# Mixture of experts on routed slots in 15 blocks of 128 instead of every expert on every token, down projection in fp32 from weights as they land

### Which function is being tuned?

```python
S, B, D, H, E, K, F = (512, 4, 512, 16, 8, 2, 2048)   # as the layer names them
...
x = _ln(src + attn_out, ln1_g, ln1_b)
tok = x.reshape(-1, d)
logits = tok @ gate_w.T + gate_b
probs = jax.nn.softmax(logits, axis=-1)
topv, topi = jax.lax.top_k(probs, K)
topv = topv / jnp.sum(topv, axis=-1, keepdims=True)
combine = jnp.zeros_like(probs).at[jnp.arange(n_tok)[:, None], topi].set(topv)
moe_out = jnp.zeros_like(tok)
for e in range(E):
    h = jax.nn.relu(tok @ w1[e].T + b1[e]) @ w2[e].T + b2[e]
    moe_out = moe_out + combine[:, e:e + 1] * h
return _ln(x + moe_out, ln2_g, ln2_b)
```

### What was edited?

Two of eight experts are used by each token, so 1024 (token, expert) pairs exist. The new code ranks the pairs of each expert, and gives them slots in 15 blocks of 128: one block for each of the 8 experts, and 7 more that go to the experts with more than 128 pairs; their number is read into registers for the loads. Each block loads the whole of its expert's weights, in 4 steps, so 60 steps of 2 MB replace 32.

- GpSimd builds a one-hot matrix tokens by slots; TensorE gathers the tokens of two blocks with it (`gather`), and scatters a block's weighted result into four accumulators (`scatter`).
- `up` has the tokens as the stationary side and 512 hidden columns of a quarter as the moving side, still with three fp32r products, and adds `b1` as a one-hot product; the result is transposed (`turn`).
- `down` is one plain fp32 product on `w2` as it lies in the landing buffer, of which there are three; `w2` and the hidden values are no longer split.
- A router section on VectorE and TensorE ranks the pairs before the first block, in place of four gate steps that were spread over the first expert.
- The loops over experts become straight code.

The diff, cut to its core (the semaphores' declarations, the path that turns `b1` into rows and most of the router's small steps are left out):

```diff
+MX = MB - ME
+MS = MB * NFB
...
+        PAIRS = -(-MB // 2)
+        U_BANK, T_BANK, Y_BANK, G_BANK = 4, 5, 6, 7
+        G_USES = [(-1, x, 0, f) for x in (0, 1) for f in (0, 1)]
+        for j_ in range(PAIRS):
+            G_USES.append((8 * j_, "slots", 2 * j_, 0))
+            G_USES.append((8 * j_ + 1, "weights", j_, 0))
+            if j_ + 1 < PAIRS:
+                G_USES += [(8 * j_ + 2, 0, j_ + 1, 0), (8 * j_ + 3, 0, j_ + 1, 1)]
+            if 2 * j_ + 1 < MB:
+                G_USES.append((8 * j_ + 4, "slots", 2 * j_ + 1, 0))
+            if j_ + 1 < PAIRS:
+                G_USES += [(8 * j_ + 5, 1, j_ + 1, 0), (8 * j_ + 6, 1, j_ + 1, 1)]
+        G_BY_ACT = [kind in (0, "slots") for _, kind, _, _ in G_USES]
...
+                m.xg = [[sb(f"block_in{j}_{x}", [P, KC, 2 * P], F32R, stack=part) for x in ("hi", "lo")] for j in range(2)]
+                m.whi = [sb(f"w{j}_hi", [P, 2, FB * D], F32R, stack=part) for j in range(1)]
+                m.wlo = [sb(f"w{j}_lo", [P, 2, FB * D], F32R, stack=part) for j in range(1)]
...
+                m.raw2 = sb("raw2", [P, FB * D], stack=part)
+                m.h = sb("hidden_T", [P, 2, FB * P], stack=part)
+                m.hot = sb("slots", [P, 2, NT, 2 * P], F32R, stack=part)
+                m.hot2 = sb("slots_second", [P, NT, P], stack=part)
...
+            def weights(j, n):
+                i, q = divmod(n, NFB)
+                e = experts[i]
+                at_ = slice(e, e + 1) if i < ME else bass.ds(e, 1)
+                k = n % (2 + j)
+                if n >= 2 + j:
...
+                if n + 2 == ME * NFB:
+                    sp.wait_ge(s["experts"], 1)
+                    for i in range(MX):
+                        experts.append(sp.value_load(m.ei[0:1, i:i + 1], min_val=0, max_val=ME - 1))
+                if n + 2 < MS:
+                    weights(0, n + 2)
+                weights(1, n)
...
+                j, o = i // 2, i % 2
+                if j >= 2 and o == 0:
+                    pool.wait_ge(s["g_full"], g_index("slots", 2 * j - 3) + 1)
+                dst = m.hot[:, j % 2, :, o * P:(o + 1) * P]
+                for k in range(2):
+                    for t in range(NT):
+                        z = pool.tensor_scalar(dst[:, t, :] if k == 0 else m.hot2[:, t, :], m.lane[:],
+                                               m.lat[:, i, k * NT + t:k * NT + t + 1], None, ALU.is_equal)
+                    z.then_inc(s["hot"], 1)
...
+            def upper(j, n):
+                act.wait_ge(s[f"raw{j}_{n % 2}"], 16 * (n // 2 + 1))
+                if n >= 2:
+                    act.wait_ge(s[("up_full", "down_full")[j]], n - 1)
+                act.activation(m.whi[j][:, n % 2, :], m.raw[j][:, n % 2, :], ACT.Copy).then_inc(s[f"w{j + 1}_hi"], 1)
...
+                act.wait_ge(s["down_full"], NFB * (i + 1))
+                act.wait_ge(s["w_slots"], i // 2 + 1)
+                if i:
+                    act.wait_ge(s["scattered"], i)
+                act.activation(m.y[0][:], PB[:, Y_BANK, :], ACT.Copy, scale=m.ws[:, i:i + 1]).then_inc(s["y_hi"], 1)
+            for n in range(MS + 3):
+                for u, (step, *_) in enumerate(G_USES):
+                    if step == n - 1 and step >= 0 and G_BY_ACT[u]:
+                        gathered(u)
+                if n >= 6 and (n - 6) % NFB == 0:
+                    blocks_out((n - 6) // NFB)
+                if n + 1 < MS:
+                    upper(0, n + 1)
+                if n < MS:
+                    act.wait_ge(s["up_full"], n + 1)
+                    if n >= 2:
+                        act.wait_ge(s["turned"], n - 1)
+                    act.activation(m.hid[:, n % 2, :], PB[:, U_BANK, :], ACT.Relu).then_inc(s["up_out"], 1)
+                if 1 <= n <= MS:
+                    act.wait_ge(s["turned"], n)
+                    if n >= 3:
+                        act.wait_ge(s["down_full"], n - 2)
+                    act.activation(m.h[:, (n - 1) % 2, :], PB[:, T_BANK, :], ACT.Copy).then_inc(s["h_done"], 1)
             post_sd(act, m, 1)
...
+            pe.wait_ge(s["gate_chain"], GATE_STEPS)
+            for t in range(NT + 1):
+                for i in range(min(t + 1, NT)):
+                    last = pe.matmul(PB[:, Y_BANK, t * ME:(t + 1) * ME], m.before[:] if i == t else m.gones[:],
+                                     m.both[:, i, :], start=(i == 0), stop=(i == min(t, NT - 1)))
...
+            def gather(u):
+                step, kind, j, f = G_USES[u]
+                if u >= 4:
+                    pe.wait_ge(s[g_out(u - 1)[0]], g_out(u - 1)[1])
+                z = g_bank(u)
+                if kind == "slots":
+                    for t in range(NT):
+                        last = pe.transpose(PB[:, z, t * P:(t + 1) * P],
+                                            m.hot[:, j // 2 % 2, t, j % 2 * P:(j % 2 + 1) * P].bitcast(F32), ident[:])
+                elif kind == "weights":
+                    for o in range(blocks_of(j)):
+                        for t in range(NT):
+                            last = pe.matmul(PB[:, z, o * ME:(o + 1) * ME], m.hot[:, j % 2, t, o * P:(o + 1) * P].bitcast(F32),
+                                             m.comb[:, t, :], start=(t == 0), stop=(t == NT - 1))
+                else:
+                    w = blocks_of(j) * P
+                    pe.wait_ge(s["hot"], 3 * (2 * j + blocks_of(j)))
+                    for k in range(2):
+                        for t in range(NT):
+                            at_ = (2 * f + k) * P
+                            last = pe.matmul(PB[:, z, k * 2 * P:k * 2 * P + w], m.x[kind][:, t, at_:at_ + P],
+                                             m.hot[:, j % 2, t, 0:w], start=(t == 0), stop=(t == NT - 1))
+                last.then_inc(s["g_full"], 1)
+            for u in range(4):
+                gather(u)
...
+            def up(n):
+                i, q = divmod(n, NFB)
+                j, o = divmod(i, 2)
+                pe.wait_ge(s["w1_lo"], n + 1)
+                if q == 0:
+                    if o == 0:
+                        for x in (0, 1):
+                            pe.wait_ge(s[("g_act", "g_dve")[x]], g_out(g_index(x, j, 1))[1])
+                    pe.wait_ge(s["bias_on"], i + 1)
+                if n == 0:
+                    pe.wait_ge(s["b1_split"], 3)
+                if n:
+                    pe.wait_ge(s["up_out"], n)
+                pe.matmul(PB[:, U_BANK, :], m.bsel[0:64, i % 2, :], m.b1s[:, q * FB * P:(q + 1) * FB * P], start=True, stop=False)
+                for k in range(KC):
+                    for x, w in ((0, m.whi), (1, m.whi), (0, m.wlo)):
+                        last = pe.matmul(PB[:, U_BANK, :], m.xg[j % 2][x][:, k, o * P:(o + 1) * P],
+                                         w[0][:, n % 2, k * FB * P:(k + 1) * FB * P], start=False,
+                                         stop=(k == KC - 1 and w is m.wlo))
+                last.then_inc(s["up_full"], 1)
+            def turn(n):
+                pe.wait_ge(s["up_out"], n + 1)
+                if n:
+                    pe.wait_ge(s["h_done"], n)
+                for c in range(FB):
+                    last = pe.transpose(PB[:, T_BANK, c * P:(c + 1) * P], m.hid[:, n % 2, c * P:(c + 1) * P], ident[:])
+                last.then_inc(s["turned"], 1)
+            def down(n):
+                i, q = divmod(n, NFB)
+                pe.wait_ge(s["h_done"], n + 1)
+                pe.wait_ge(s[f"raw1_{n % 3}"], 16 * (n // 3 + 1))
+                if q == 0 and i:
+                    pe.wait_ge(s["y_lo"], i)
+                w = m.raw[1][:, n % 3, :] if n % 3 < 2 else m.raw2[:]
+                for c in range(FB):
+                    last = pe.matmul(PB[:, Y_BANK, :], m.h[:, n % 2, c * P:(c + 1) * P], w[:, c * D:(c + 1) * D],
+                                     start=(q == 0 and c == 0), stop=(q == NFB - 1 and c == FB - 1))
+                last.then_inc(s["down_full"], 1)
+            def scatter(i):
+                pe.wait_ge(s["y_lo"], i + 1)
+                pe.wait_ge(s["g_act"], g_out(g_index("slots", i))[1])
                 for t in range(NT):
-                    pe.transpose(PB[0:ME, 0, t * P:(t + 1) * P], m.comb[:, t, :], ident[:]).then_inc(s["ct_full"], 1)
...
-                for k in range(KC):
-                    for w, x in ((m.whi, 0), (m.wlo, 0), (m.whi, 1)):
-                        at_ = k * FB * P + c * P
-                        last = pe.matmul(PB[:, c % 4, :], w[0][:, f % 2, at_:at_ + P], m.t1T[x][:, k, :],
-                                         start=(n == 0), stop=(n == 3 * KC - 1))
-                        n += 1
...
-                    if first and not (isinstance(e, int) and e == 0):
-                        pe.wait_ge(s["e_added"], e * NT + (t - NT + 1))
-                    for n, (x, w) in enumerate(((m.hh, m.whi), (m.hl, m.whi), (m.hh, m.wlo))):
```

(226 more changed lines are left out.)

223 lines of the change are left out of this document (105 added, 118 removed).

### Where does the old version spend its time?

How to read it: one execution, slowest core, us unless ns; L and a number is a source line. 1 busy time by engine, 2 the same in 40 slices (tenths; PEclk the granted TensorE clock), 3 DMA queues, 4 the chain that set the end, 5 groups by cost and what they waited for, 6 DMA issues and landing times.

```text
span 3325.5 us, 49166 instructions
## 1 busy us (share of the span) xinstructions
PE 3060.1 (92%) x19957; PEld 2317.8 (70%) x19957; DVE 1460.0 (44%) x2269; ACT 1396.7 (42%) x2007; POOL 261.3 (8%) x178
## 2 busy tenths in 40 slices
PE   8999999999976979999999999977686999999997
PEld 6787777877754758888887887432232778888886
DVE  3432343234365533234433443679917443333333
ACT  3654565446443134344443443344324443444342
POOL 1000000000000010000000000058720000000000
PEclk9999999999988989999999999988899999999999
DMA  3100110010022030011100100200030222222220
GB/s 134 41 31 11 41 41 31 11 41 14 1 97 71 33 131 26 16 41 41 41 11 31 41 14 1 82 26 0 0 122 0 101 77 101 101 99 78 100 101 13
DMA packets 46293, 165.55 MB, mean 50 GB/s; under 512 B 7944, under 2 KB 8456, under 8 KB 39600
## 3 DMA queue, kind: packets, MB, share of 16 engines
q1 hardware_dynamic: 46128, 163.06, 14.0%
HBM read 160.95 MB, written 2.10 MB: 49 GB/s over the span
## 4 chain that ended last, share of the span: by engine, by line
PE 77%; DVE 12%; issue 5%; ACT 5%; DMA 1%; POOL 0%; DVEq 0%; SPq 0%; ACTq 0%; POOLq 0%
PE banks L492 17%; PE banks L480 14%; PE banks L2033 11%; PE banks L2048 11%; PE banks L500 5%; PE banks L535 4%; DVE banks L1684 3%; PE banks L860 2%; PE banks L550 2%; PE banks L1134 1%; DVE E_weighed L1693 1%; DVE A_ctx_lo L637 1%; PE banks L1177 1%; PE banks L438 1%; PE banks L605 1%
## 5 line engine op out<-in xcount | busy, mean ns | idle before, releaser
L666 DVE TENSOR_REDUCE A_maxima<-A_probs 128x1 f32<-128x402 f32 (+1 forms) x192 | 128.5, 704 | 417.5 <-ACT A_probs L329 415.8
L664 DVE CUSTOM_DVE_ANT_0 D_probs<-banks,D_score_bias 128x402 f32<-128x402 f32 (+1 forms) x192 | 131.4, 712 | 384.2 <-PE banks L500 298.2
L1891 ACT ACTIVATE F_hidden<-banks,F_b 128x512 f32<-128x512 f32 x128 | 88.3, 690 | 424.0 <-PE banks L2033 424.0
L2201 DVE TENSOR_TENSOR F_hidden_lo<-F_hidden,F_hidden_hi 128x512 fp32r<-128x512 f32 x128 | 88.4, 691 | 393.7 <-ACT F_hidden_hi L1897 393.7
L1596 PE MATMUL banks<-E_weighed,ident 128*128 128x512 f32 x256 | 145.5, 719 | 69.5 <-POOL E_weighed L1446 51.2
L2033 PE MATMUL banks<-F_tok_T_hi,F_w_hi 128*128 128x512 f32 x512 | 203.2, 397 | 0.0
L2033 PE MATMUL banks<-F_tok_T_hi,F_w_lo 128*128 128x512 f32 x512 | 202.9, 396 | 0.0
L2033 PE MATMUL banks<-F_tok_T_lo,F_w_hi 128*128 128x512 f32 x512 | 202.7, 396 | 0.0
L2048 PE MATMUL banks<-F_w_hi,F_hidden_lo 128*128 128x512 f32 x512 | 200.6, 392 | 0.0
L2048 PE MATMUL banks<-F_w_hi,F_hidden_hi 128*128 128x512 f32 x512 | 199.8, 390 | 0.0
L2048 PE MATMUL banks<-F_w_lo,F_hidden_hi 128*128 128x512 f32 x512 | 199.2, 389 | 0.0
(11 more groups left out here) (360 smaller groups left out, 6613.2 us busy)
## 6 DMA issues: line engine op xcount, KB each, us to landing
F_raw<-in_F_w_dram SPq DMA_DIRECT2D x64, 1024.0 KB, 6.7
A_ctx_raw<-in_ctx_dram SPq DMA_DIRECT2D x32, 804.0 KB, 4.4
D_ctx_raw<-in_ctx_dram SPq DMA_DIRECT2D x32, 804.0 KB, 4.4
C_w_raw<-in_C_w_qkv_dram SPq DMA_DIRECT2D x4, 1536.0 KB, 7.4
F_w_in<-in_F_w_in_dram SPq DMA_DIRECT2D x1, 3072.0 KB, 10.2
C_w_o<-in_C_w_o_dram SPq DMA_DIRECT2D x1, 2048.0 KB, 11.2
E_w_in_x<-in_E_w_in_dram SPq DMA_DIRECT2D x1, 2048.0 KB, 8.1
E_w_in_gate<-in_E_w_in_dram SPq DMA_DIRECT2D x1, 2048.0 KB, 13.1
```

Of the source, the lines that this page charges most:

```text
L664: ins = dve.tensor_tensor_reduce(dst, src, side, 1.0, NEG, ALU.add, ALU.max, mx)
L666: ins = dve.tensor_reduce(mx, m.p[:, j, t0:t0 + n], AX.X, ALU.max)
L1891: act.activation(m.hid[:, c % 2, :], PB[:, c % 4, :], ACT.Relu, bias=b1(m, e, f, c)).then_inc(s["h_relu"], 1)
L2201: dve.tensor_tensor(m.hl[:, c % 2, :], m.hid[:, c % 2, :], m.hh[:, c % 2, :].bitcast(F32), ALU.subtract)\
```

### How long did it take before?

| what | value |
|---|---|
| median of three runs | 3331.41 us |
| profiled execution, its own time | 3327.36 us |
| its span | 3325.5 us |
| TensorE matmuls busy in the span | 3060.1 us (92%) |
| VectorE, ScalarE, GpSimd busy | 1460.0, 1396.7, 261.3 us |
| loads of the experts' weights (`F_raw`), 64 of 1 MB | 6.7 us from issue to landing (median) |
| `E_w_in_x` and `E_w_in_gate`, 2 MB each, issued in this order with only small loads between | 8.1 and 13.1 us to landing |
| upper part of a 1 MB weight tile, ScalarE (L1867) | 1904 ns each, 64 times |
| lower part of it, VectorE (L2153) | 2289 ns each, 64 times |
| an fp32r product of 512 columns (L2033), 24 of them back to back | 5.60 us |

### Faster or slower?

Run time went down by 4.9%.

The changed kernel takes 3167.79 us (median of four runs, 3161.81 to 3171.2) against 3330.97 us before (3328.72 to 3336.97): ratio 0.9505, 95% interval 0.9487 to 0.9524, so 163 us less. The profiled execution took 3167.68 us, its span is 3165.9 us.

The account below looks back on a forecast made before the run. TensorE was taken to bound the mixture: 441 (steps) + 111 (blocks) + 10 (waits) + 37 (router) + 3 (tail) = 602 us against 717 us, 115 us less, so 3216 us, range 3180 to 3262 us.

Parts of the forecast that it names:

- the router: Section before the first `up`: VectorE steps, table load, ranking products, GpSimd's slots and first gather, together about 37 us exposed.
- 2 MB of weights in each step: Weight loads in the blocks: about 6.5 us for 2 MB against a 9.3 us step, so the queue should keep up.
- its way to the other side: Non-overlapping 1 MB loads: 120 at 6.7 us take 804 us, DMA-bound, about 3450 us; chance of slower by over 0.2% 0.05.
- The step that failed: Pricing of TensorE operations in the blocks: 7.35 us a step, 441 us for 60; 7.4 us a block, 111 us for 15.
- `turn`: Transposing the hidden values in each step: 4 transposes at 0.22 us, 0.9 us.
- slots turned: Transposing the one-hot matrix of each block: about 0.9 us.
- slot weights: Products giving each slot of a block its weight: 8 records at 0.176 us, 1.4 us.
- `up` with bias: Up projection and bias in each step: 13 products at 0.231 us, 3.0 us.
- `down`, per step: Down projection in each step: 4 plain fp32 products at 0.86 us, 3.4 us.
- gather, per block: Gathering tokens for each block: 16 products at an estimated 0.2 us, between 0.12 and 0.231, about 3.2 us.
- scatter, per block: Scattering each block's weighted result into the accumulators: about 1.9 us.
- waits between steps: Allowance for waits between the steps, over all blocks: 10 us.

### Why the prediction missed: right mechanism, terms of a step sized at the wrong clock

**The main cause of the gain.** TensorE bounds the mixture before and after, and routing leaves it less to do. With every expert on every token it ran from the gate products to its last product in 716 us; in 15 blocks of 128 slots it needs 552 us, of which 38 us lie before the first block. It is busy in 511.84 of 513.80 us of the blocks. Three runs bear this out. With 12 blocks in place of 15 the kernel took 3062.05 us, and each block left out saved 34.4 us in the trace. With the fp32 down projection alone, all experts still on all tokens, the kernel took 3421.34 us, 89 us more than before. And with the down projection of the blocks put back to three fp32r products it took 3133.51 us, 34 us less than the changed kernel with its fp32 product. So the routing by itself gives 199 us (3332.2 us before, in the same series, to 3133.51 us), and the plain fp32 product gives 34 of them away again. With all experts on all tokens it gives away 89 us, as it then runs on 128 chunks of four products instead of 60.

**What the prediction had right.** It said that TensorE stays the bound and that the splits on ScalarE and VectorE stay hidden, and the trace shows both. It said that the router would expose about 37 us before the first `up`; 38.3 us were measured (2594.97 to 2633.25 us). That total is partly luck: it counted a table load, which in fact ran beside the gate products, and put the ranking products at 0.176 us a record where they took 0.22 us. The chain of waits has 14.1 us of GpSimd in this stretch, 10.1 us of VectorE, 6.2 us of ranking and 5.6 us of gathering, and 2.2 us between instructions.

It said that 2 MB of weights in each step would keep up. In the changed kernel the loads landed in 5.3 us each while DMA was busy 67%, and with two landing buffers in place of three it took 3166.24 us, the same. So its way to the other side, 120 loads of 6.7 us that do not overlap, did not come. The Trainium skill, "DMA: Bandwidth & Descriptors", section "Bandwidth", gives 6.15 us and 341 GB/s for 1 MB, measured with loads that GpSimd issues. Here SyncE issues them, and their 5.3 us to landing are shorter; the measurement decides.

**The step that failed** is the price of the short TensorE operations. The prediction summed 562 us for the blocks (441 for the steps, 111 for what a block adds, 10 for waits); they took 514.2 us, 48 us less, the size of the miss of 3216 against 3167.79 us. In the table `turn` transposes the hidden values of a step, "slots turned" the one-hot matrix of a block, and "slot weights" are the products with 8 columns that give each slot its weight.

| term | predicted us | measured us | over the blocks |
|---|---|---|---|
| `turn`, 4 transposes, per step | 0.9 | 0.44 | 28 less |
| `up` with bias, per step | 3.0 | 3.38 | 23 more |
| `down`, per step | 3.4 | 3.44 | 2 more |
| gather, per block | 3.2 | 1.88 | 20 less |
| slots turned, per block | 0.9 | 0.44 | 7 less |
| slot weights, per block | 1.4 | 0.85 | 8 less |
| scatter, per block | 1.9 | 1.83 | 1 less |
| waits between steps, over the blocks | 10 | 2 idle, 5 at a lower clock | 3 less |

The rest, some 6 us, is the first pair's gather, which falls before the first block, and rounding. The 10 us for waits had no row behind them. The end of the kernel was to grow by 3 us and is 0.5 us shorter.

The transposes were priced at 0.22 us each, from 16 transposes in 3.58 us right behind a wait of 9 us, and the products with 8 columns at 0.176 us, from the gate products that follow (32 records in 5.64 us). Two stretches of the kernel before show it (length, busy us and instructions of PE, PEld, DVE, ACT, POOL, then the granted clock, the DMA share and GB/s): the one with these operations, and one of the mixture's steady part:

```profile
2579.00:2590.50 11.50, 9.16 (x49) 8.86 (x49) 7.43 (x7) 4.57 (x8) 0.00 (x0) 0.65 0.53 184
...
2857.00:2946.00 89.00, 89.00 (x387) 72.20 (x387) 31.42 (x28) 35.64 (x40) 0.00 (x0) 1.00 0.28 96
```

In the blocks, at 0.99, a transpose takes 0.11 us (4 in 0.44 us) and a record with 8 columns 0.106 us (16 in 1.69 us). The factor of two between 0.22 and 0.11 us is that of the two clock levels. The same operation can be seen at both levels after the change: the ranking products, issued while the clock was at 0.50, take 0.22 us a record (28 in 6.16 us). So a price read right behind a wait was a price near the lower level, and the full loop paid half of it. The Trainium skill, "TensorE: Matmul & The Clock Gate", section "What's actually happening", says that the throttled clock is the default and that activity releases it. The trace agrees: 0.53 right behind the wait, 0.99 in the blocks. One exception, a fall without a wait, stands in the last section.

The gather's products of 256 columns were put at 0.2 us, between bounds of 0.12 and 0.231 us, without a reason for a place near the upper one. They take 0.117 us (8 in 0.94 us), half of what 512 columns take, so the lower bound was the right price.

One error went the other way and hid part of the miss: `up` was priced as 13 equal products at 0.231 us. The bias product on 64 rows takes 0.43 us, and the product after it 0.34 us until the next one starts; the chain of waits gives 0.43 + 2.95 = 3.38 us for `up`, 0.38 us more in every step.

### What carries over to other kernels?

Before taking a duration from a row, read the granted clock of its stretch and what the engine did before: here a transpose behind a wait took 0.22 us and one in the full loop 0.11 us. TensorE was busy for over 99% of the blocks, and there time followed its operations alone: the change of precision, which freed the other engines but gave TensorE more to do (a plain fp32 product at 0.86 us where three fp32r products take 0.69 us), lost time, and a third buffer and fewer splits bought nothing. Splitting an algorithmic change from the change of precision that came with it showed that one half of it worked against the other.

### What did the runs show that was not expected?

The clock can fall while TensorE is busy. In three of the 15 blocks' 60 steps the twelve `up` products took 4.5 us instead of 2.95 us, each time right behind the 16 records with 8 columns of the slot weights (1.69 us). The chain of waits of the changed kernel around one of them, and its granted clock (columns as above):

```profile
2709.01 1.68 PE banks L2151 x16
2710.69 0.42 PE banks L2180
2711.11 4.52 PE banks L2183 x12
2715.63 0.46 PE banks L2194 x4
```

```profile
2709.00:2711.10 2.10, 2.10 (x19) 1.84 (x17) 0.34 (x4) 2.06 (x2) 0.00 (x0) 1.00 1.00 358
2711.10:2712.70 1.60, 1.60 (x7) 1.33 (x7) 1.34 (x4) 0.43 (x1) 0.00 (x0) 0.82 1.10 352
2712.70:2716.00 3.30, 3.30 (x12) 2.52 (x12) 1.63 (x1) 0.33 (x1) 0.00 (x0) 0.57 0.61 231
```

PE has no idle time in these 7 us, yet the clock goes from 1.00 to 0.57 on average. It happens after three of the seven such groups of 16 and costs 1.6 us each. The kernels with 12 blocks, with two landing buffers and with the split down projection have three, three and four such slow `up`s, every one again right behind such a group. That these products are the cause was not isolated, nor why only some of the groups are followed by it.

The bias product, with 64 rows instead of 128 and 512 columns, takes 0.43 us where the products beside it take 0.23 us. That the number of rows is the cause was not isolated.

GpSimd's comparison of 128x128 elements takes 0.6 us (median of 120), but nine of the 120 take 2.4 to 2.5 us. All nine overlap a subtraction of 2048 columns on VectorE, which takes 2.29 us in most cases. One of them, in a group of four comparisons that takes 4.28 us where 2.33 us are usual:

```profile
2693.14 2.29 DVE L2331 TENSOR_TENSOR F_w_lo<-F_raw,F_w_hi 128x2048 fp32r<-128x2048 f32 x1 [5.20 <-ACT F_w_hi L1978]
...
2693.36 4.28 POOL L1924 TENSOR_SCALAR F_slots_second<-F_lane,F_slot_in_block 128x128 f32<-128x128 f32 x4
```

In the blocks this is off the chain and costs nothing. The first of the nine is on it, before the first block: it lies beside VectorE's subtraction for `b1` (2612.94 to 2615.23 us), and the first four comparisons take 4.59 us, 2.3 us more than usual, within the 38.3 us before the first `up`. Moving that subtraction away was not tried, so the overlap is not shown to be the cause.
